# Sixteen SBUF-to-SBUF copies of a triangular inverse issued from three DMA queues instead of two

### What does this kernel compute?

```python
def _delta_rule(q, k, v, beta):
    q = q * dk ** (-0.5)
    S0 = jnp.zeros((b, h, dk, dv), dtype=v.dtype)
    def step(S, inp):
        q_t, k_t, v_t, b_t = inp
        v_new = (v_t - jnp.einsum('bhd,bhdm->bhm', k_t, S)) * b_t[..., None]
        S = S + jnp.einsum('bhd,bhm->bhdm', k_t, v_new)
        o_t = jnp.einsum('bhd,bhdm->bhm', q_t, S)
        return (S, o_t)
```

### What was edited?

The groups 0, 3, 6, ... 15 are copied by SyncE (six), 1, 4, ... 13 by ScalarE (five), and 2, 5, ... 14 by GpSimd (five), which issues them after its clearing of YT and before its wait for Kc. GpSimd's copies count on a semaphore of their own, and whoever waited for all sixteen waits for eleven and five.

```diff
--- before.py
+++ after.py
@@ -329,6 +329,7 @@
         yt_zero = sem("yt_zero")
         yt_ready = sem("yt_ready")
         yc_loaded = sem("yc_loaded")
+        yc_third = sem("yc_third")
         kbd_act = sem("kbd_act")
         kc_loaded = sem("kc_loaded")
         vc_loaded = sem("vc_loaded")
@@ -451,7 +452,8 @@
         def key_rows_free(eng, c):
 
             if c == 0:
-                eng.wait_ge(yc_loaded, 16 * G)
+                eng.wait_ge(yc_loaded, 16 * 11)
+                eng.wait_ge(yc_third, 16 * 5)
             if c >= KB:
                 eng.wait_ge(wk_done, c - KB + 1)
 
@@ -525,7 +527,7 @@
                              k_rows[4 * s:4 * s + 4].rearrange("g h t x -> (h t) g x")).then_inc(kc_loaded, 16)
 
             sp.wait_ge(yt_ready, 1)
-            for g in range(0, G, 2):
+            for g in range(0, G, 3):
                 sp.dma_start(Yc[:, g // 4, g % 4].rearrange("p c r -> p (c r)"),
                              YT[HG * g:HG * g + HG].rearrange("p t c r -> p t (c r)")).then_inc(yc_loaded, 16)
             sp.wait_ge(vt_stored, 16 * G)
@@ -662,6 +664,10 @@
             turn(None, fixed(B - 1))
             pool.wait_ge(kbd_used, 2 * NS)
             nc.gpsimd.memset(YT, 0.0).then_inc(yt_zero, 1)
+            pool.wait_ge(yt_ready, 1)
+            for g in range(2, G, 3):
+                pool.dma_start(Yc[:, g // 4, g % 4].rearrange("p c r -> p (c r)"),
+                               YT[HG * g:HG * g + HG].rearrange("p t c r -> p t (c r)")).then_inc(yc_third, 16)
             pool.wait_ge(kc_loaded, 16 * NS)
             for c in range(NC):
                 key_rows_free(pool, c)
@@ -844,7 +850,7 @@
                                ).then_inc(kt_taken, 1)
 
             act.wait_ge(yt_ready, 1)
-            for g in range(1, G, 2):
+            for g in range(1, G, 3):
                 act.dma_start(Yc[:, g // 4, g % 4].rearrange("p c r -> p (c r)"),
                               YT[HG * g:HG * g + HG].rearrange("p t c r -> p t (c r)")).then_inc(yc_loaded, 16)
             act.wait_ge(kc_loaded, 16 * NS)
@@ -1576,7 +1582,8 @@
                                                KQ[:, s, c].rearrange("p j w t -> p (j w t)"), ident[:, :])
                 last.then_inc(kt_done, 1)
 
-            pe.wait_ge(yc_loaded, 16 * G)
+            pe.wait_ge(yc_loaded, 16 * 11)
+            pe.wait_ge(yc_third, 16 * 5)
             def turned(c):
 
                 pe.wait_ge(ws_ready, c + 1)
```

### What did one profiled run look like?

One profiled execution on the slowest core, in us unless ns is written; L12 is line 12 of the kernel. 1 busy time (PEld: TensorE's weight loads), 2 busy tenths in 40 slices (PEclk: granted clock), 3 DMA queues, 4 the chain that ended last, 5 costly groups with the idle time before them and its releaser, 6 DMA issues.

```text
span 928.7 us, 18846 instructions
## 1 busy us (share of the span) xinstructions
PE 578.1 (62%) x7188; PEld 413.9 (45%) x7189; DVE 434.4 (47%) x1036; ACT 283.0 (30%) x606; POOL 177.7 (19%) x214
## 2 busy tenths in 40 slices
PE   2887777766604030027766633585499999999960
PEld 2665555544503020025555522464266666666640
DVE  1698787868249994014433344567111111111116
ACT  1044545438711130026111133111133333333323
POOL 4222222110300000043333200047211111111112
PEclk9887979779955575559555555776699999999995
DMA  5000000001980036550000078013211111111117
GB/s 145 23 24 24 25 24 23 1 1 35 242 208 3 1 47 109 186 140 4 4 5 5 4 272 272 0 58 123 73 41 46 45 45 45 45 45 45 46 30 271
DMA packets 48804, 64.63 MB, mean 70 GB/s; under 512 B 7352, under 2 KB 38104, under 8 KB 48608
## 3 DMA queue, kind: packets, MB, share of 16 engines
q1 hardware_dynamic: 44128, 51.94, 19.7%
q0 software_dynamic: 3520, 9.49, 2.9%
q10 hardware_dynamic: 1088, 2.23, 1.1%
HBM read 37.49 MB, written 21.56 MB: 64 GB/s over the span
## 4 chain that ended last, share of the span: by engine, by line
PE 47%; DVE 20%; issue 11%; DMA 7%; SPq 5%; ACT 5%; POOL 4%; DVEq 0%; ACTq 0%; POOLq 0%
PE ps L1742 15%; PE ps L1757 7%; DVE arena L1141 4%; DVE arena L1064 3%; PE ps L1491 3%; PE ps L1654 2%; PE ps L1460 2%; POOL expert_in L691 2%; PE ps L1618 2%; SPq L529 2%; PE ps L1640 2%; PE ps L1750 2%; PE ps L1600 2%; PE ps L1677 2%; ACT arena L448 2%
## 5 line engine op out<-in xcount | busy, mean ns | idle before, releaser
L1742 PE MATMUL ps<-arena 128*128 x320 | 152.8, 601 | 1.1 <-ACT arena L924 1.1
L1407 DVE TENSOR_TENSOR pair_id<-other,arena 128x1 uint32<-128x1 f32 x40 | 6.4, 159 | 182.2 <-DMA pair_out<-arena,pair_id 182.1
L699 POOL DMA_INDIRECT pair_out<-arena,pair_id x40 | 38.5, 963 | 206.7 <-ACT arena L939 203.7
L1742 PEld LDWEIGHTS ps<-arena 128*128 128x128 f32 x320 | 58.5, 193 | 43.8 <-issue 41.8
L1757 PE MATMUL ps<-arena 128*128 x320 | 75.8, 380 | 0.8 <-ACT arena L934 0.8
L1064 DVE SCALAR_TENSOR_TENSOR arena<-arena,taps 128x257 f32<-128x257 f32 x144 | 63.8, 511 | 10.2 <-ACT arena L746 10.1
L1600 PE MATMUL ps<-arena 64*32 64x64 f32 x1088 | 17.6, 250 | 81.6 <-DVE arena L1218 73.7
L1491 PE MATMUL ps<-arena 128*128 128x257 f32 (+1 forms) x192 | 58.4, 457 | 5.2 <-ACT arena L735 4.9
L1757 PEld LDWEIGHTS ps<-arena 128*128 128x128 f32 x320 | 57.8, 190 | 7.6 <-issue 1.5
L1600 PEld LDWEIGHTS ps<-arena 64*32 64x32 f32 x1088 | 13.6, 118 | 86.2 <-issue 86.0
L1491 PEld LDWEIGHTS ps<-arena 128*128 128x128 f32 x192 | 42.8, 231 | 18.7 <-ACT arena L746 4.7
(11 more groups left out here) (211 smaller groups left out, 1127.1 us busy)
## 6 DMA issues: line engine op xcount, KB each, us to landing
arena<-in_W SPq DMA_DIRECT2D x24, 512.0 KB, 8.7
arena<-expert_in SPq DMA_DIRECT2D x40, 129.0 KB, 2.0
gram<-arena SPq DMA_DIRECT2D x16, 272.0 KB, 6.0
arena<-gram SPq DMA_DIRECT2D x4, 1088.0 KB, 11.0
arena<-pair_out SPq DMA_DIRECT2D x8, 512.0 KB, 6.9
v_rows<-arena SPq DMA_DIRECT2D x16, 136.0 KB, 8.0
k_rows<-arena SPq DMA_DIRECT2D x16, 136.0 KB, 4.1
arena<-arena ACTq DMA_DIRECT2D x8, 272.0 KB
```

The source lines that it names most:

```text
L699: nc.gpsimd.indirect_dma_start(out=pair_out, out_offset=bass.IndirectOffsetOnAxis(ap=pair_id[:, j.slot:j.slot + 1], axis=0), in_=ys[:, j.s ...
L1742: last = mm(ps[:, bank + j.slot, :], xsT[:, j.slot, c * P:(c + 1) * P], w[:, ds(e, 1), c, :].rearrange("p o f -> p (o f)"), start=(c == 0) ...
```

### How fast was the old version?

| | |
|---|---|
| median of 3 runs | 929.04 us (926.68 to 929.5) |
| profiled execution, its own time | 930.5 us |
| its span in the profile | 928.7 us |
| mean granted TensorE clock | 0.763 of full |
| busy: TensorE matmul, VectorE, ScalarE, GpSimd | 578.1, 434.4, 283.0, 177.7 us |
| SyncE's queue q1, ScalarE's q10, GpSimd's q0 | 51.94, 2.23, 9.49 MB |

### Did it help?

The edit cost 0.59% of the run time.

| | before | changed |
|---|---|---|
| median of 20 runs | 927.43 us (922.41 to 930.93) | 931.0 us (928.13 to 939.34) |
| ratio of the runs | | 1.0059, interval 1.0039 to 1.0079 |
| span of the profiled execution | 928.7 us | 926.9 us |
| VectorE's wait for Kc and Yc | 49.3 us | 54.2 us |

The account below looks back on a forecast made before the run. The prediction took SyncE's queue alone, with Yc copies behind the Kc loads, to end VectorE's 49.3 us wait. Sum: 929.0 - 5.5 (two fewer SyncE copies) + 0.5 (third queue sharing engines) = 924.0 us, range 915 to 930.

Parts of the forecast that it names:

- a third queue shares the engines with Kc, which I put at 0.5 us: In VectorE's wait for Kc and Yc: GpSimd's copies share the DMA engines with the Kc loads, adding 0.5 us.
- The gain from fewer copies on SyncE's queue: At the end of VectorE's wait: SyncE issues two of eight Yc copies fewer, 2 x 2.73 = 5.5 us off the path.
- A limit of about 100 GB/s on each queue: Yc copies: each queue limited to about 100 GB/s, from 278 KB per copy in a median 2.73 us of issue.
- If the half of the DMA engines that is busy is already full, the same bytes take the same time: Rival for the Yc copies: busy engines already full, so no change in time; chance of same 0.20.
- GpSimd's queue moves its copies at a quarter of the others' rate: Rival: GpSimd's five Yc copies take 52 us instead of 14, land at 411, time about 932; chance of slower 0.10.
- After 408 the chain moves as a whole: After VectorE's wait ends at about 408 us: the chain is the same arithmetic and only shifts as a whole.

### Why was the prediction wrong?

**What was predicted.** 924 us, range 915 to 930, with 0.70 for faster. The measured 931.0 us lies outside and on the other side. The main cause is that GpSimd's five copies and ScalarE's five were in flight together as soon as the triangle was ready, and held the DMA engines (0.94 busy) while SyncE's queue had the four Kc loads to do. SyncE's own Yc copies stand behind those loads, so they began 27.6 us after the triangle instead of 14.6. That is 13.0 us of delay; the shorter row of copies gave back 8.1; the wait before the next arithmetic grew from 49.3 to 54.2 us, by 4.9, and the measured ratio of 1.0059 is 5.5 us.

**The step that failed: "a third queue shares the engines with Kc, which I put at 0.5 us".** It is the term of the sum that was mis-sized, and it measured 13.0 us. With GpSimd's copies held back until Kc was loaded, the first of SyncE's copies began at 14.3 us again and the wait was 46.6 us (kernel 920.34 us beside 929.51). With ScalarE's copies held back in place of them it began at 17.7 us, the wait also 46.6 us (925.0 beside 928.36). GpSimd's copies alone stopped SyncE's queue for 6.0 us and cost 3.1 us of delay; both queues' copies together stopped it for 10.0 us and cost 13.0. So neither queue of copies alone makes the whole of it. Nor is it the number of early copies: with ten on ScalarE's queue and none on GpSimd's, SyncE's first copy began at 14.0 us. The trace of the kernel before bore a warning that I passed over: in the first 4 and the next 8 us after the triangle, while Kc was loading, the DMA engines were already at shares of 0.66 and 0.71 with only two queues at work. I looked at the stretch from 373 to 400 us, where the share fell from 0.69 to 0.45, and not at the one in which GpSimd's copies would run.

**How the engines were held.** From 4 to 12 us after the triangle the changed kernel had the engines 0.94 busy with 173 packets of ScalarE's and GpSimd's queues, none of SyncE's, at 68 GB/s; before it was 135 GB/s with 0.66 MB of SyncE's. ScalarE's copies themselves were slowed: 89 packets took 36.3% of sixteen engines' 8 us, 0.52 us each, where before 209 took 43.3%, 0.27 us each. A second execution of the same kernel showed the same, with 163 packets at a mean of 62 GB/s. The Trainium skill (DMA: Bandwidth & Descriptors, Queues, rings and completion order) says that each DMA engine goes round its queues and changes only when it has drained a group of descriptors from one. That agrees with a queue that moves nothing for 8 us while transfers are this slow, though the traces don't name the engines, and how the turns were taken was not tried.

**Part of the slowness is which groups go together.** With the three queues given groups 0 to 5, 6 to 10 and 11 to 15, the same 8 us moved 133 GB/s, SyncE's queue stood for about 6.3 us instead of 10.0, the delay was 7.5 us instead of 13.0 and the wait 50.4 us (one trace; its time, 929.02 us, can't be told from that of the kernel before). That groups 1 and 2, the first of ScalarE and GpSimd, disturb each other is shown only in this way; whether it is by what they read or by what they write was not tried. The Trainium skill (SBUF — State Buffer, Door 1: The DMA port swizzle) puts partitions 8 to 15 and 16 to 23, from which they read, on different ports. By that table their reads would not meet, so it doesn't explain the halved rate.

**The gain from fewer copies on SyncE's queue: right.** I took 2 x 2.73 = 5.5 us. In the changed kernel the piece from SyncE's first copy to the restart shrank by 8.1 us. Taken by itself, six copies by SyncE and ten by ScalarE with no third queue, the kernel took 921.53 us beside 929.51 (ratio 0.9911, interval 0.988 to 0.9943), and the wait was 43.6 us, 5.7 less than before. It also shows that SyncE's queue did set the end, and that ScalarE had room for two more copies.

**"A limit of about 100 GB/s on each queue": not so.** The term of 5.5 us was taken from times of issue and holds without this reading. With GpSimd's copies held back until Kc was loaded, SyncE's queue alone, with hardly anything but Yc copies, moved 185 GB/s in the 3 us from 379 to 382, at a share of 0.53. The 203 GB/s that I read from 373 to 380 in the kernel before were not two queues of Yc copies either: SyncE's 761 packets held 0.80 MB, about 1.05 KB each, so most of them were still Kc's (a Yc copy's packets on these queues are about 2.1 KB).

**"If the half of the DMA engines that is busy is already full, the same bytes take the same time": false in this form.** The kernel with six and ten copies moves the same bytes and ends sooner.

**"GpSimd's queue moves its copies at a quarter of the others' rate": not what happened.** The path to a slower kernel that I named was GpSimd's copies landing last. (Five at a quarter of the rate would be 4 x 5 x 2.73 = 55 us and not the 52 that I wrote.) All were issued by 3.6 us after the triangle and each landed at most 26.4 us after its issue, so by 29.4 us, long before SyncE's last at 54.2. The loss came from what these early copies held up, and not from their own landing. With GpSimd in ScalarE's place, eight copies each, SyncE's first copy began at 17.9 us and the wait was 53.7 us, but the time (ratio 1.0028, interval 0.9997 to 1.0059) can't be told from no change.

**"After 408 the chain moves as a whole": right within scatter.** The rest took 520.3 us before and 519.4 us changed; a second execution of the changed kernel took 524.1.

### What carries over to other kernels?

What a further DMA queue starts early can be taken from what the other queues carry then: here SyncE's queue went from 0.66 MB in 8 us to nothing. Ask which transfer stands at the head of the queue that ends last, and read the DMA share and rate of the stretch in which the new transfers would run, not of the stretch that is to be shortened. Here moving two copies from the last queue to the one beside it (921.53 us), or holding the third queue until the loads at the head had landed (920.34 us), gave a gain over about 929.5 us, where the early third queue made a loss.

### What did the runs show of the hardware that was not expected?

- The DMA engines' busy share can rise while the rate falls by half: 0.94 at 68 GB/s with ScalarE's and GpSimd's copies in flight together, 0.71 at 135 GB/s with ScalarE's and the Kc loads.
- One queue can stop another for microseconds: SyncE's had no packet for about 1.3 us at the most beside ScalarE's early copies (three traces), for about 6 us beside GpSimd's (two), and for 10.0 us beside both (two), or 6.3 with the groups in blocks (one).
- The Yc copies of SyncE and ScalarE occupy about half the engines: the share stood at 0.45 to 0.53 where one or both had only such copies in flight. GpSimd's copies ran beside ScalarE's at a joint share of 0.94, and alone with a little of Kc at 0.84 of their own, so they must have reached engines that ScalarE's left free. The Trainium skill (DMA: Bandwidth & Descriptors, Why a DMA increments its semaphore by 16 and not by 1) says that a copy runs on the largest number of engines up to 16 that divides the slowest dimension of both its sides. For 8 partitions copied to 128 that is 8 engines; on the hardware queues, it says, they are always the lowest-numbered, and on GpSimd's eight in a row from a moving start. Shares of about 0.5 and of 0.84 to 0.94 agree with it.
- GpSimd issued a 272 KB copy in 0.63 to 0.92 us in every run, where ScalarE's and SyncE's issues in the changed kernel grew to 7.6 and 13.26 us. On these two a long issue showed here that the transfers behind it were held up, on GpSimd's it did not.
